# Order of work at the start of a fused attention kernel: normalising the first rows, and the first cross-attention scores

## What was changed

On VectorE, `norm_group(0, 0, 1)` stands ahead of `fold_weights()`. As that writes `xn` while the weights are being folded, the second staging buffer of the transposed Wq moves from `xn` to `ln_out`, which has the same size. On TensorE, tile 0's cross scores stand ahead of the first half of group 1's projections, and on ScalarE the two exponentials of tile 0 are put between the readings of those projections, one ahead of each of the first two. The self-attention's order stays.

```diff
-        wqT_stage = (k_sq[:, 1], flat(xn[:]))
+        wqT_stage = (k_sq[:, 1], flat(ln_out[:]))
...
                 if ph == CROSS:
+                    scores(ph, 0, 0, 0)
                     first_work(ph, 1)
-                    scores(ph, 0, 0, 0)
...
                 if ph == CROSS:
-                    work(ph, 1, 1, False)
+                    work(ph, 1, 1, False, [lambda b=b: exps(ph, 0, 0, b) for b in range(2)])
                 else:
                     read_gram(1)
                     for j in range(KPAIR):
                         read_pair(ph, 1, 1, j)
-                for b in range(2):
-                    exps(ph, 0, 0, b)
-                if ph == SELF:
+                    for b in range(2):
+                        exps(ph, 0, 0, b)
                     for j in range(KPAIR, KPAIR + 4):
                         read_pair(ph, 1, 1, j)
...
             constants()
+            norm_group(0, 0, 1)
             fold_weights()
-            norm_group(0, 0, 1)
             attention(CROSS)
```

## The program it belongs to

```python
# x: 64 x 64 x 256, ctx: 64 x 64 x 128, fp32
def cross(h, ctx, mask, Wq, Wk, Wv, Wo):          # 16 heads of 128, 8 key/value heads
    q, k, v = h @ Wq, ctx @ Wk, ctx @ Wv          # split into heads, k and v repeated twice
    attn = softmax(where(mask, q @ k.T / sqrt(128), -inf))
    return (attn @ v) @ Wo
x = x + cross(layernorm(x), ctx, ...)
x = x + ffn(layernorm(x), ...)    # causal self-attention with rotary embedding, then 8 experts, top 2
```

## Where the time went without the edit

| what | value |
|---|---|
| time, median of 3 runs | 1836.28 us (1835.3 to 1837.07) |
| the profiled execution's own time, and its span | 1836.71 us, 1834.6 us |
| TensorE (PE) matmuls busy | 1738.8 us, 95% of the span |
| VectorE (DVE), ScalarE (ACT), GpSimd (POOL) busy | 69%, 40%, 35% |
| chain of work that ended last: PE, DVE | 82%, 10% |
| 34 us from the start: PE idle ahead of the first rows' transposes, put down to DVE `xn` L1345 | 5.29 us |
| 67 to 73 us: PE idle ahead of tile 0's transposes of probabilities, put down to POOL `prob` L1750 | 5.51 us |
| first low part of a folded product on DVE starts at | 17.14 us |
| third folded product (`b_out`, pair 2) on PE starts at | 21.21 us |
| last folded product's low part on DVE ends at about | 34.87 us |
| last reading by ACT of group 0's projections ends at about | 56.2 us |

### Its profile

The page is one execution under the profiler, slowest core; times in us unless marked ns, Lnnn a source line. Parts: engine busy times, 40 slices in busy tenths (PEclk is TensorE's granted clock), DMA queues, the critical chain, the costliest instruction groups (busy, mean ns, idle before and its releaser), DMA issues.

```text
span 1834.6 us, 35363 instructions
## 1 busy us (share of the span) xinstructions
PE 1738.8 (95%) x12177; PEld 1565.2 (85%) x12177; DVE 1274.3 (69%) x3001; ACT 736.8 (40%) x1542; POOL 644.9 (35%) x504
## 2 busy tenths in 40 slices
PE   6799999999999996899999999999999989999998
PEld 5788898888988876889888888888988977887887
DVE  4466777767777675667766667676666677876776
ACT  4334344343443443343433344433433434444443
POOL 0111111111111106444444444444444415655665
PEclk8999999999999998999999999999999989999999
DMA  4001010100101041111111111111111132111100
GB/s 164 4 23 31 27 40 26 35 28 26 40 26 37 19 155 29 41 47 41 45 45 37 44 46 39 38 46 37 43 46 46 34 94 64 35 48 58 35 13 24
DMA packets 102370, 80.41 MB, mean 44 GB/s; under 512 B 9616, under 2 KB 100884, under 8 KB 101780
## 3 DMA queue, kind: packets, MB, share of 16 engines
q1 hardware_dynamic: 102292, 79.41, 15.1%
HBM read 41.62 MB, written 16.78 MB: 32 GB/s over the span
## 4 chain that ended last, share of the span: by engine, by line
PE 82%; DVE 10%; issue 3%; ACT 2%; DMA 1%; POOL 1%; SPq 0%; DVEq 0%; POOLq 0%; ACTq 0%
PE b_proj L509 28%; PE b_out L509 19%; PE b_score L509 18%; PE b_pv L509 10%; PE b_pv L745 3%; PE b_misc L509 2%; DVE keys L1523 2%; DVE U L1286 1%; PE b_misc L587 1%; DVE keys L1509 1%; ACT prob L1056 1%; DVE summed L1435 1%; DMA qT<-in_L_xattn_Wo_dram 1%; DVE qT L1687 1%; ACT k_sq L1022 0%
## 5 line engine op out<-in xcount | busy, mean ns | idle before, releaser
L509 PE MATMUL b_proj<-hT,weights 128*128 128x256 f32 x3456 | 434.8, 285 | 13.2 <-DVE keys L1509 11.5
L509 PEld LDWEIGHTS b_proj<-hT,weights 128*128 128x128 f32 x3456 | 422.2, 193 | 16.2 <-issue 14.1
L509 PE MATMUL b_out<-weights,U 128*128 128x512 f32 (+1 forms) x2048 | 399.3, 348 | 3.3 <-DVE summed L1436 3.3
L509 PEld LDWEIGHTS b_out<-weights,U 128*128 128x128 f32 x2048 | 317.2, 191 | 76.6 <-issue 15.9
L1750 POOL TENSOR_TENSOR prob<-prob,sm 128x512 f32<-128x512 f32 x128 | 143.3, 1140 | 586.1 <-DVE sm L1406 394.1
L509 PEld LDWEIGHTS b_score<-keys,qT 128*128 128x128 f32 x2048 | 248.9, 192 | 4.5
L509 PE MATMUL b_score<-keys,qT 128*128 128x64 f32 (+1 forms) x2048 | 246.5, 274 | 0.0
L1286 DVE TENSOR_TENSOR U<-b_pv,U 128x512 fp32r<-128x512 f32 x256 | 164.6, 684 | 90.2 <-ACT U L959 89.6
L959 ACT ACTIVATE U<-b_pv 128x512 fp32r<-128x512 f32 x256 | 140.0, 595 | 212.7 <-PE b_pv L509 211.8
L509 PE MATMUL b_pv<-PT,V 64*128 64x256 f32 (+1 forms) x1152 | 155.7, 340 | 9.1 <-DVE U L1286 6.3
L959 ACT ACTIVATE qT<-b_proj,norm_w 128x256 f32<-128x256 f32 x256 | 107.5, 472 | 141.0 <-PE b_proj L509 141.0
(11 more groups left out here) (164 smaller groups left out, 2383.8 us busy)
## 6 DMA issues: line engine op xcount, KB each, us to landing
mask_rot<-qT SPq DMA_DIRECT2D x256, 64.0 KB, 2.0
xin<-in_x_dram SPq DMA_DIRECT2D x16, 256.0 KB, 2.8
res<-in_x_dram SPq DMA_DIRECT2D x16, 256.0 KB, 2.8
x_scratch<-summed SPq DMA_DIRECT2D x32, 128.0 KB, 2.0
y_scratch<-ln_out SPq DMA_DIRECT2D x32, 128.0 KB, 2.1
xin<-y_scratch SPq DMA_DIRECT2D x16, 256.0 KB, 2.7
res<-y_scratch SPq DMA_DIRECT2D x16, 256.0 KB, 2.7
mask_rot<-keys SPq DMA_DIRECT2D x64, 64.0 KB, 2.0
```

Source lines behind the costliest of these rows:

```text
L509: return nc.tensor.matmul(dst, lhsT, rhs, start=start, stop=stop, skip_group_check=True)
```

## A guess before measuring

Behind the first 90 us the kernel was taken to be TensorE-bound, so start-up savings should reach the end. The terms 2.3 + 6.4 + 1.5 made about 10 us, giving 1826 us, range 1821.5 to 1831.

## Timing with the edit

| | kernel before | after the change |
|---|---|---|
| median (lowest to highest) | 1836.53 us (1835.24 to 1837.13) | 1826.53 us (1824.54 to 1827.44) |
| span of the profiled execution | 1834.6 us | 1825.3 us |
| TensorE busy, share of the span | 1738.8 us, 95% | 1738.6 us, 95% |

The account below looks back on a forecast made before the run.

Parts of the forecast that it names:

- That time saved at the start reaches the end: First 90 us, TensorE not yet fed without gaps: time saved there should reach the end, as the kernel is TensorE-bound behind them.
- The first part: Start-up: rows' normalisation on VectorE moved ahead of the low parts; 4.0 us less about 1.7 of folding slip saves 2.3 us.
- The second part: Tile 0's scores ahead of half of group 1's projections: softmax done at 66.5, first step's transposes about 6.4 us earlier.
- 1 to 2 us more from the clock: First step's transposes, 1.97 us against 0.87 later: without the idle time ahead, a higher granted clock gives 1 to 2 us.
- The strongest way to the other side: Start-up: folding slips 5 us or more, throttled by the new gap; first step only swaps one wait for another; 1838 us.

## Afterwards

### Why the prediction was right

The main cause of the 10.0 us (1836.53 to 1826.53): tile 0's softmax now runs while TensorE does half of group 1's projections. TensorE's idle time ahead of the first transposes of probabilities fell from 5.51 to 0.29 us, and a wait of 1.57 us for group 1's rows, behind group 0's projections, to 0.31, as the scores that now stand there do not need these rows. With the scores and exponentials moved alone, the kernel took 1829.12 us against 1836.39, a ratio of 0.9964 (0.9950 to 0.9977); with the normalisation moved alone, the second and smaller cause, 1834.04, a ratio of 0.9986 (0.9977 to 0.9995). Within the intervals the two add.

- **That time saved at the start reaches the end.** Right. Behind the first 95 us the trace is the old one shifted by 8.6 us: in 60 us of the loop PE is busy 59.66 us with 440 products in both, at the full clock. The profiled spans differ by 9.3 us; what lies between 8.6, 9.3 and 10.0 is within what executions of one kernel differ by (1824.5 to 1827.4).
- **The first part: 4.0 us of normalisation off the path, less about 1.7 for a slip of the folding, 2.3 in all.** Right in its steps, and its size came out partly by luck. x was forecast to land at 18.0 and landed at 18.4; TensorE's third product of the folding, which needs a bank that the first low part frees, now behind the normalisation, started at 23.26 instead of 21.21; the last low part ended 2.3 us later, 0.3 of which was there already as Wo landed later in that execution. So the first rows' transposes started only 1.56 us earlier, or 1.70 with this part alone, not 2.3. What made up the rest was not in the forecast: with 1.44 instead of 5.29 us of idle time ahead of them these transposes took 0.64 instead of 1.10 us, and the projections started 2.03 us earlier, or 2.41 with this part alone. Alone, the part measured 2.35 us by the medians. Loading x ahead of Wo took the slip away in the trace (no gap ahead of the third product), but Wo then landed 0.6 to 1.0 us later, and the time, 1824.82 against 1824.98 us, showed no difference.
- **The second part: 6.4 us between the scores' new place and the exponential held up by a reading.** Right: the piece from the end of group 0's projections to the transposes fell from 17.39 to 10.90 us, 6.49. The forecast held both waits: it let the scores start at 56.2, where the projections had started at 57.53, and hid the softmax's 5.5 us but for the exponential held up by a reading, which cost 0.6 us, not 0.8. TensorE's order alone is not enough. With TensorE's order changed but the two exponentials left behind ScalarE's readings, the wait was 5.19 us again and the time 1835.22 us, a ratio of 0.9992 to the kernel before.
- **1 to 2 us more from the clock, 1.5 in the sum.** The mechanism was right and the size is not settled. At the spot it was 1.89 us: the granted clock (a share of 2.4 GHz) behind the softmax rose from 0.72 to 1.00. But 1.29 us went back behind the next gap, at 0.53 instead of 0.72, and that was not reckoned with, which leaves 0.6 us. This is not so in every execution: of the five traces with the full clock behind the softmax, three took 7.05 to 7.34 us for the work behind the next gap, and two, a second one of the changed kernel among them, 6.07 and 6.08, as little as the 6.05 of the kernel before. There all 1.9 us stayed. With only the wait filled by products nobody needs in the kernel before, the clock behind it rose in the same way and the time did not change (1836.89 against 1836.39 us, ratio 1.0001, 0.9992 to 1.0011). So the term is 0.6 or 1.9 us by single traces and at most 1.5 by that run's interval, and it can't be told from no gain.
- **The strongest way to the other side: a slip of 5 us or more, and the wait only swapped for VectorE's next normalisation.** In the profiled execution it did not happen. The low parts had caught up with ScalarE again by the fourth pair, as VectorE had some 0.6 us to spare in most pairs, so the slip stayed at 2 us. A part of it showed in one other trace, that with the exponentials left behind the readings: the folding ran at a granted 0.71 behind its new gap of 2.45 us and slipped by 3.7 us, and the first rows' transposes came 0.2 us earlier than before instead of 1.56. The next normalisation does hold TensorE in step 0, but for as long as before: the second half of tile 0's products with V starts 9.34 us behind the end of tile 1's scores in both.

What stays open: how the account of the clock ends in single executions. In stretches that the change does not touch, the offset between the two profiled kernels wandered from 8.6 us at 95 us to 10.4 at the first product with the Gram matrix (a product of the self-attention stage), 7.9 at the last and 9.3 at the end, and two traces of the changed kernel differ by 4.2 us at 87 us already.

### What to carry to other kernels

In a start-up without a tile in flight, look for the first chain that crosses several engines (here scores, maximum, exponential, sum, multiplication: 5.5 us) and put independent TensorE work behind its start instead of ahead of it; then check the order of each engine in the chain, since one engine left in its old order can bring the whole wait back (5.19 of 5.51 us here). Work moved ahead into an idle engine costs what it then waits for: ask when its data land before counting its full length as saved. Compare traces by pieces between the same instructions, take more than one trace, and count a gain of clock only when the time shows it.

### What the runs showed of the hardware that was not expected

- The cost of a gap is not its length alone. With the exponentials left behind, TensorE idled 5.19 us and then worked 9.9 us at a granted 0.50 (1.2 GHz), though it was busy for 9.86 of them with the transposes and tile 1's scores; in the kernel before, a gap of 5.51 us ahead of the same instructions was followed by a mean of 0.72 over 7.10 us. Together gap and clock put the end of tile 1's scores 9.6 us behind that of the whole change (80.00 against 70.15, less 0.3 that it was behind at the end of group 0's projections). The Trainium skill's page "TensorE: Matmul & The Clock Gate", section "HAM oscillation — how this bites in real kernels", says that a wait of TensorE (there for a DMA) can send its clock down so that the work behind it starts slow. This trace agrees, with a granted 0.50 behind the 5.19 us.
- The same 96 projections in the same order took 13.85 us at a granted 0.81 in one execution of the changed kernel and 11.52 us at 1.00 in another, with gaps of 1.4 and 1.5 us ahead of them in both. By these 2.3 us a single trace of a change worth 2 us can show it as 0 or as 4.
- In the kernel before, filling the wait for the softmax with products nobody needs moved the low clock rather than removing it: 0.72 became 1.00 behind the filled wait, and tile 0's products with V and output projection behind the next gap took 7.05 instead of 6.05 us. With the wait closed by the new order, two traces of four lost as much there (7.34 and 7.29 us, at a granted 0.53 and 0.54) and two nothing (6.07 and 6.08 at 0.72), though the gap ahead was 2.64 or 2.65 us in all of them.
